# Laying the hand-written step orders of all five engines anew in an eight-core graph network kernel

### What does this kernel compute?

```python
x = _layernorm(x + _L0(x, adj, W, a))          # h = x@W (128 wide); e = leaky(f1_i + f2_j), masked; out = [softmax(e)@h, h]
x = _layernorm(x + _L1(x, adj, Wq, ..., bo))   # 8 heads of 32: softmax(mask(q@k.T / sqrt(32))) @ v, then @ Wo.T + bo
x = _layernorm(x + _L2(x, adj, W, a_src, a_dst))  # one head of 256: leaky(e_src_i + e_dst_j), masked, softmax, @ Wh
x = _layernorm(x + _L3(x, adj, ...))           # 4 heads of 256 with elu, then one head over the 1024 features with elu,
                                               # then a feed-forward net, a layer norm with gamma and beta
```

### What was edited?

The five strings of `TURNS` are replaced. Each holds the same steps of the same streams as before, the same number of each, in another order between the streams; SP has 45 steps, PE 225, ACT 337, POOL 28 and DVE 356. Since the tensor engine's string also deals the PSUM banks, those follow the new order. No instruction is added, dropped or changed, and `HEADS`, `STAGES` and all generators stay as they are.

```diff
--- before.py
+++ after.py
@@ -122,32 +122,31 @@
 
 TURNS = {
     "sp":
-        "9g0 16g1 8b0 8b1 1d0 1d1 1e0 1e1",
+        "9g0 16g1 8b0 8b1 1d0 1e0 1d1 1e1",
     "pe":
-        "2a0 1w0 1a0 1a1 1a0 1a1 1a0 2a1 3a0 1a1 2a0 2a1 1w0 3a1 2g0 1w0 2g0 1y0 1g0 3y0 3w0 1g0 1w0 1g1 1w0 1p0 1g1 "
-        "1g0 1w0 2g1 2p0 1g0 1p0 1y1 1g0 2p0 1h0 1g0 2p0 1y1 1p0 1g0 2p0 1h0 2y1 1w0 1g0 1h0 3p0 1g1 1p0 1h0 1p0 1h0 "
-        "1w0 1g1 3h0 1g1 2f0 1g1 5f0 1g1 1h1 4f0 1g1 2f0 1g1 2h1 2u0 1g1 4u0 1b0 1u0 1h1 3u0 2h1 1b0 1o0 2h1 2o0 1u0 "
-        "1f1 1u0 1f1 2u0 1f1 1b0 3f1 2o0 1f1 1o0 4u0 1o0 1f1 1b0 2o0 1f1 1o0 4f1 2o0 1c0 2u1 1c0 3u1 1c0 2u1 1b1 1c0 "
-        "1u1 1c0 2u1 1o1 1c0 1b1 2o1 1u1 2c0 2u1 1c0 1u1 1c0 1o1 1b1 1c0 2o1 4u1 1d0 1b1 1c0 2o1 1d0 2o1 1d0 2o1 1c1 "
-        "1e0 4c1 1e0 1c1 1e0 6c1 2d1 1e1 1d1 2e1",
+        "2a0 1w0 3a0 2a1 1a0 1a1 1a0 1a1 1a0 1a1 1w0 2a0 2a1 1w0 3a1 2g0 2w0 2g0 1y0 1g0 1y0 1w0 2y0 1g1 2w0 1g0 1g1 "
+        "2w0 1g0 2p0 2g1 1p0 1g0 1p0 1y1 1p0 1g0 1p0 1h0 1y1 1g0 2p0 1g0 2p0 1y1 1h0 1y1 2p0 1g0 1h0 1p0 1g1 1p0 2h0 "
+        "2p0 1g1 1w0 2h0 1g1 1h0 1g1 3f0 1g1 4f0 1h1 1f0 1g1 2f0 1h1 2f0 1g1 1f0 1h1 1g1 1h1 6u0 1b0 3u0 2h1 1u0 1h1 "
+        "1o0 1b0 1h1 2o0 1u0 2f1 3u0 1f1 1o0 1b0 2f1 2o0 1u0 1f1 1u0 1o0 1f1 2u0 1b0 2o0 6f1 3o0 2u1 1c0 1u1 1c0 4u1 "
+        "1b1 1c0 3u1 1c0 1o1 1b1 1c0 1o1 1c0 1o1 3u1 1c0 1u1 1o1 1c0 1b1 2o1 1u1 1c0 3u1 1c0 1b1 1c0 1o1 1c0 1o1 1d0 "
+        "2o1 1d0 2o1 5c1 1e0 1c1 1e0 1d0 4c1 1e0 2c1 2d1 1e1 1d1 2e1",
     "act":
-        "2a0 1w0 1a0 1a1 1a0 1a1 4a0 1a1 6a0 1a1 1a0 1a1 1a0 11a1 3g0 2y0 1g0 1y0 3g0 1y0 1g0 1w0 2g0 1g1 3g0 1p0 2g0 "
-        "1w0 1g1 3p0 6g0 1y1 2g0 2p0 1g0 1p0 2g0 2p0 1y1 2g0 1p0 1g0 1y1 1p0 1g0 1h0 3g0 1p0 1g0 1p0 1g0 2p0 2g1 1p0 "
-        "1h0 9g1 1f0 1g1 1f0 2g1 1f0 2g1 10f0 2g1 2f0 9g1 1h1 1g1 2u0 1g1 2u0 1g1 1u0 1g1 1u0 1g1 3b0 1u0 3b0 1u0 2b0 "
-        "1u0 1h1 1u0 4b0 1o0 4b0 1f1 2u0 1o0 2u0 1b0 1o0 3b0 1o0 1b0 2f1 2b0 2f1 1b0 2f1 1u0 1o0 1u0 1f1 1u0 1o0 1u0 "
-        "1o0 4b0 1f1 3b0 2f1 1b0 2f1 3o0 2f1 2o0 4u1 2c0 3u1 6b1 1u1 1c0 2b1 2u1 1c0 1o1 1c0 1b1 1c0 5b1 1c0 1b1 1c0 "
-        "1b1 3c0 1u1 3c0 1u1 1o1 1c0 2u1 2o1 4b1 1c0 1b1 1c0 2b1 1c0 1b1 1c0 4u1 1b1 1d0 4b1 1o1 2b1 2o1 1b1 1c0 1d0 "
-        "1o1 1c0 2o1 1c0 2o1 1e0 4c1 1e0 16c1 1d1 2c1 1d1 2e1",
+        "2a0 1w0 4a0 1a1 4a0 1a1 2a0 1a1 2a0 1a1 1a0 3a1 1a0 9a1 5g0 1w0 2y0 1g0 1y0 1g0 1y0 4g0 1w0 1g1 3g0 2p0 1g1 "
+        "1g0 2p0 4g0 1y1 1p0 2g0 1p0 3g0 1p0 1g0 1p0 3g0 1p0 1g0 1y1 1p0 1h0 1g0 1y1 2g0 2p0 3g0 1p0 2g1 1p0 1g1 1h0 "
+        "1g1 2p0 8g1 1f0 1g1 1f0 3g1 1f0 2g1 4f0 1g1 2f0 1g1 5f0 4g1 1h1 1f0 4g1 2u0 2g1 1u0 1g1 1u0 1g1 2u0 5b0 1u0 "
+        "2b0 1h1 1b0 3u0 1o0 7b0 1u0 1b0 1o0 1u0 1f1 2u0 1o0 1b0 1o0 4b0 1f1 3b0 1f1 1o0 1u0 1o0 1u0 1o0 2f1 2u0 1f1 "
+        "1b0 1f1 5b0 6f1 1b0 1f1 1b0 2o0 1f1 1o0 1u1 1o0 1u1 1o0 4u1 2b1 1u1 3b1 1u1 1b1 1u1 2b1 1u1 1b1 1c0 1o1 1c0 "
+        "1b1 1c0 4b1 1c0 2b1 6c0 1u1 1o1 2u1 1o1 1u1 1o1 3b1 1c0 1b1 1c0 2b1 2c0 2u1 1b1 1u1 1c0 1u1 1o1 1b1 1o1 1c0 "
+        "3b1 1o1 2b1 1c0 1b1 2c0 1b1 1c0 1b1 1d0 2c0 4o1 1d0 1o1 4c1 1e0 4c1 1e0 12c1 1d1 2c1 1d1 2e1",
     "pool":
-        "1a0 1g0 1a1 1g1 4h0 1h1 1f0 2h1 1u0 1h1 1f1 1d0 1u1 1e0 1d0 1e0 1d0 1e0 1d1 1e1 1d1 1e1 1d1 1e1",
+        "1a0 1a1 1g0 1g1 4h0 1h1 1f0 1h1 1u0 2h1 1f1 1d0 1u1 1e0 2d0 2e0 1d1 1e1 1d1 1e1 1d1 1e1",
     "dve":
-        "5a0 4a1 1a0 6g0 1a1 2g0 1a1 1g1 5g0 1g1 1g0 1g1 1y0 1g1 1g0 1g1 2g0 1g1 1g0 1g1 3g0 1g1 6g0 1g1 10g0 1h0 14g0 "
-        "1y1 3g0 1w0 3g0 1h0 1g1 1h0 5g1 1w0 4g1 1h0 4g1 1h0 1g1 1h0 1g1 3h0 2g1 4h0 2g1 1f0 7g1 1f0 1g1 1f0 2g1 2f0 "
-        "1g1 2f0 5g1 1h1 5g1 1f0 3g1 1f0 4g1 2f0 1g1 1f0 1g1 1f0 2g1 4f0 7g1 1h1 5g1 5b0 1h1 4b0 1h1 6b0 2h1 1b0 1h1 "
-        "1b0 1o0 5h1 1o0 1h1 2f1 1b0 1o0 6b0 1f1 1b0 1o0 1f1 1b0 1o0 2f1 1b0 1f1 7b0 2o0 2b0 1f1 3o0 5f1 1o0 4f1 1o0 "
-        "10b1 2c0 5b1 1o1 1b1 1c0 1o1 2c0 8b1 2o1 1c0 3b1 1o1 6b1 1o1 2b1 1o1 1b1 1o1 1d0 4o1 1d0 1c0 1c1 2d0 1c1 1e0 "
-        "1c1 1e0 1d0 1e0 1d0 1e0 1c1 1e0 1c1 1e0 1d0 1e0 1c1 1e0 1d0 1c1 1d0 1e0 1d0 1e0 6d1 2e1 1d1 1e1 1d1 5e1 2d1 "
-        "2e1",
+        "4a0 1a1 1a0 4a1 1a0 7g0 1a1 1g0 1g1 3g0 1g1 1g0 3g1 2g0 2g1 1g0 1y0 6g0 1g1 1w0 7g0 1g1 11g0 1h0 12g0 1y1 6g0 "
+        "1h0 3g1 1h0 7g1 1h0 1w0 6g1 1h0 1g1 1h0 1g1 2h0 2g1 1h0 2g1 1h0 1g1 3h0 3g1 1f0 5g1 1f0 3g1 1f0 4g1 4f0 1h1 "
+        "7g1 1f0 3g1 1f0 6g1 4f0 2g1 4f0 8g1 1h1 3b0 1h1 5b0 1h1 1b0 1h1 3b0 1h1 3b0 3h1 1o0 1b0 4h1 1o0 2b0 1f1 6b0 "
+        "1f1 2o0 2b0 1o0 1f1 2b0 1f1 3b0 3f1 1b0 1o0 1b0 1o0 1b0 1o0 1f1 2b0 6f1 1o0 3f1 3o0 17b1 3c0 2o1 4b1 1c0 1o1 "
+        "1b1 2o1 5b1 1o1 4b1 1c0 2b1 1c0 3b1 1o1 1c0 5o1 3c1 6d0 1c1 1e0 1c1 2d0 1e0 1c1 1e0 1d0 1e0 1d0 2e0 1c1 2e0 "
+        "2d1 1e0 4d1 2e1 1d1 2e1 1d1 4e1 1d1 1e0 1d1 2e1",
 }
 
 
```

### Where does the old version spend its time?

How to read it: one execution, slowest core, us unless ns; L and a number is a source line. 1 busy time by engine, 2 the same in 40 slices (tenths; PEclk the granted TensorE clock), 3 DMA queues, 4 the chain that set the end, 5 groups by cost and what they waited for, 6 DMA issues and landing times. The chain is left out here.

```text
span 352.0 us, 5002 instructions; the slowest of 8 cores (344.0 to 352.0 us)
## 1 busy us (share of the span) xinstructions
PE 312.3 (89%) x1646; PEld 217.0 (62%) x1646; DVE 211.5 (60%) x551; ACT 204.9 (58%) x467; POOL 32.7 (9%) x35
## 2 busy tenths in 40 slices
PE   8679999998995879599999989999899999997870
PEld 8659667455453547266575657578576765786650
DVE  0136565477879998986938571705456383308485
ACT  2387254469773597477548892327799484227720
POOL 0102010000020000105010000100000210011222
PEclk9889995599999699899999999999999999999997
DMA  6899005225067367567421331001341422000002
GB/s 174 276 310 291 13 2 121 49 70 118 4 153 164 86 153 166 121 137 180 102 60 41 81 81 40 0 0 28 93 93 44 103 64 58 0 0 2 0 30 89
DMA packets 29720, 31.66 MB, mean 90 GB/s; under 512 B 3840, under 2 KB 27648, under 8 KB 29312
## 3 DMA queue, kind: packets, MB, share of 16 engines
q1 hardware_dynamic: 29696, 31.35, 35.7%
HBM read 9.32 MB, written 1.05 MB: 29 GB/s over the span
## 5 line engine op out<-in xcount | busy, mean ns | idle before, releaser
L810 PE MATMUL b_ring<-ptb,whb 128*128 128x512 f32 x128 | 56.8, 594 | 1.4 <-issue 0.9
L1022 ACT ACTIVATE Zg<-Zg,GQ 128x512 f32<-128x512 f32 x48 | 34.2, 716 | 21.6 <-DVE GQ L1282 21.5
L810 PEld LDWEIGHTS b_ring<-ptb,whb 128*128 128x128 f32 x128 | 23.9, 190 | 28.1 <-issue 27.7
L1293 DVE STREAM_TRANSPOSE Sg<-Zg 128x512 f32<-128x512 f32 x56 | 36.7, 689 | 3.1 <-DMA ptg<-Sg 1.6
L1282 DVE CUSTOM_DVE_ANT_1 Zg<-s_ring,mask 128x512 f32<-128x512 f32 x48 | 30.6, 681 | 8.7 <-PE s_ring L827 8.7
L730 PE MATMUL b_ring<-W,xtb 128*128 128x258 f32 x128 | 31.3, 386 | 0.3 <-ACT Zb L991 0.2
L740 PE MATMUL s_ring<-W,ht 128*128 128x258 f32 x128 | 29.1, 381 | 0.8 <-DVE ht L1331 0.8
L730 PEld LDWEIGHTS b_ring<-W,xtb 128*128 128x128 f32 x128 | 23.4, 191 | 7.6 <-issue 1.9
L740 PEld LDWEIGHTS s_ring<-W,ht 128*128 128x128 f32 x128 | 24.0, 190 | 5.4 <-DVE ht L1331 1.0
L1268 DVE CUSTOM_DVE_ANT_1 Zb<-Zb,mask 128x512 f32<-128x512 f32 x24 | 15.2, 689 | 19.0 <-ACT Zb L991 19.0
L1047 ACT ACTIVATE ex<-ht 128x1024 f32<-128x1024 f32 x8 | 8.5, 1063 | 22.5 <-DVE ht L1367 18.3
(11 more groups left out here) (221 smaller groups left out, 606.7 us busy)
## 6 DMA issues: line engine op xcount, KB each, us to landing
ptg<-Sg SPq DMA_DIRECT2D x96, 128.0 KB, 2.7
ptb<-Sb SPq DMA_DIRECT2D x48, 128.0 KB, 2.6
W<-w_dram SPq DMA_DIRECT2D x2, 1024.0 KB, 14.0
ptb<-Sg SPq DMA_DIRECT2D x16, 128.0 KB, 2.6
xb<-x_dram SPq DMA_DIRECT2D x2, 512.0 KB, 6.6
Zb<-adj_dram SPq DMA_DIRECT2D x1, 1024.0 KB, 8.3
ht<-w3t_dram SPq DMA_DIRECT2D x1, 1024.0 KB, 10.6
whb<-w4t_dram SPq DMA_DIRECT2D x1, 1024.0 KB, 13.7
```

Source lines behind the costliest of these rows:

```text
L810: last = pe.matmul(job.bank[:, :], whb[:, h % 2, j, k * P:(k + 1) * P], back_pt("b", b, h)[:, :, :, j, :].rearrange("p a t r -> p t a r"), ...
L1022: act.activation(z, z, ACT.Exp, bias=GQ[:, q % 2, g:g + 1], scale=-1.0, accum_out=zs1[:, t, HG * m + g:HG * m + g + 1]).then_inc(probs["g" ...
L1293: dve.transpose(S[p][:, half, :, tile].rearrange("p c j r -> p c (j r)"), by_c(Z[p][:, t])).then_inc(turned(p, n, t)[0], 1)
```

### How fast was the old version?

| what | value |
|---|---|
| median of 3 runs | 354.33 us (353.46 to 354.68) |
| profiled execution, its own time | 354.15 us |
| its span, first to last instruction of the slowest core | 352.0 us |
| spans of the 8 cores | 344.0 to 352.0 us |
| PE (tensor engine) matmul busy | 312.3 us, 89% |
| DVE (VectorE) busy | 211.5 us, 60% |
| ACT (ScalarE) busy | 204.9 us, 58% |
| POOL (GpSimd) busy | 32.7 us, 9% |
| mean granted clock of PE on core 0 | 0.945 of 2.4 GHz |

### What did the forecast say?

The slowest core bounds the kernel: VectorE sets one stage, TensorE nearly fills two, waits decide front and tail, and a slow clock costs time. 354.15 - 11.0 (terms) + 0.8 (later start) + 2.5 (reserve) gave 346.5 us, range 342.0 to 353.5.

### Did it help?

The kernel now needs 2.9% less time.

The new orders take 344.17 us (343.60 to 344.50, four executions) against 354.50 us (353.46 to 355.10, four) for the kernel before: a ratio of 0.971, 95% interval 0.9682 to 0.9737, so 10.3 us or 2.9% faster. The prediction said 346.5 us, 342.0 to 353.5.

A forecast was written before the change was run, and what follows sets the result against it.

The forecast's parts named there:

- the full stretch: TensorE's nearly full stage, 164 to 300.8 us: 4.3 us at most to win back, one wait of 0.9 us counted.
- the DVE stage: 98.9 to 164 us, set by VectorE: removed waits were to give -2.0 us, ends -2.7 and +4.
- The front: Kernel start to first query projection: layer 0's projection ahead of graph 1's transposes, two more weight steps done, -2.5 us.
- The clock at the weight steps: `w0.rest` steps around graph 0's first rounds: splitting their run shortens the slowest core's half-speed time, -5.0 us, ends from -8.0.
- The new wait: Between rounds 1 and 2: too little work left while VectorE frees PSUM banks, +1.0 us, ends 0 and +1.2.
- The slower rival: Clock falls ahead of graph 0's first query projection, where two transpose and two weight steps adjoin, and again later: 357.0 us, chance 0.13.
- the last rival: Listed last, it comes out even: the waits move and none goes, 354 us, chance 0.05.
- this costs only if the chain of layer 2 becomes the longer one: VectorE-set stage: later norm steps cost only if projection, softmax, attention and norm dominate; that rival 352.5 us, chance 0.12.
- On the way: `o1.attn0`: its 0.90 us wait for moved blocks goes as its softmax precedes a 16-matmul product, -0.9 us.
- the reserve: Whole kernel: allowance for waits not walked among 225 relaid TensorE steps, +2.5 us, ends 0 and +5.
- The tail: After `c1.wh`: `d0.w2` and another feed-forward product fill waits around graph 1's last attention, -1.6 us, ends 0 and -1.9.
- The slowest core starts later: Kernel start: with clock loss evened out, a core starting later than core 0 becomes the slowest, +0.8 us.

The follow-up runs named there:

- t2: The changed kernel with three of TensorE's weight steps gathered again behind the second query/key projection: 348.05 us; mean span 343.7 us against 339.1.
- t1: The kernel before with only TensorE's weight steps 3 to 8 moved to their new places: 357.7 us against 353.0.
- s1: The kernel before with only the new order from graph 0's first query projection to its layer 1 output projection: 354.9 us; mean span 348.3 us against 348.5.
- s2: The kernel before with only the new order of the stage that VectorE sets: 358.2 us against 354.4.
- h2a: The changed kernel with the old order only from graph 0's layer 1 norm to layer 2's first steps (five TensorE steps): 345.9 us, mean span 340.7 us.
- s4: The kernel before with only the new order of the tail, `d0.w2` among its waits: 354.7 us against 354.7.
- h2: The changed kernel with the old order of the stage that VectorE sets, profiled twice: no time; mean spans 336.7 and 337.1 us against 339.1.
- h2b: The changed kernel with the old order in the VectorE-set stage except its first five TensorE steps: no time; mean span 339.2 us against 339.1.
- h3: The changed kernel with the VectorE-set stage's old order and one graph 1 value projection moved ahead of round 6: 341.9 us against 354.7 for the kernel before.

### Why was the prediction right, and where not?

The time lies 2.3 us under the forecast and within its range, and the sign was right. Stretches I and II gave 7.4 us on the slowest core where 6.5 were forecast; the full stretch gave 5.4 where 0.9 were, and the DVE stage lost 3.9 where 2.0 were to be won. These two steps missed in opposite directions, and that their sum came near is luck.

- **The front, -2.5: right in size, not in its path.** 38.66 to 37.87 with two more weight steps done (1.8 us) is -2.6. The first attention was forecast near 24.5 and came at 25.50; the weight step ahead of it was counted with 0.9 us and has 16 passes, 1.7 us. The new wait of 2.15 us for ACT's leaky ReLU was foreseen only as "banks", and some of the win came from fewer waits behind.
- **The clock at the weight steps, -5.0: right. The new wait, +1.0: right by itself, but not the only one.** The turned tile was forecast at 61 to 65 us on the slowest core; it came at 62.33 on core 1 and at 64.97 at most. The wait was forecast at about 1 us: 1.16. The cores were to lie within 4 us of each other; they lie 5.1 apart, 337.1 to 342.2. With no fall at the weight steps on most cores this was nearer to the -8.0 end, less 2.2 us of added waits: the new II takes 64.27 us at full clock, the old one took 62.10 on core 5. These 2.2 us lie over the end of +1.2; the largest wait is one that the forecast does not have, 1.79 us ahead of round 6 for round 5's maxima. The reason given, the long run of thin work, is half of it: t2 shows that gathering three steps brings the fall back, t1 that spreading them is not enough. What else of the new order holds the clock, fewer waits between the steps or the shorter way to the next large product, the runs don't separate.
- **The slower rival** did not come in the kernel after, but s1 shows its mechanism at work, one weight step away. Had the old front been kept, it would have taken all of stretch II's win. Whether transposes hold the clock up, the rule that the prediction took from the Trainium skill ("TensorE: Matmul & The Clock Gate", Part 4: PE-mode transpose), is not decided by this: two transposes stood ahead of the weight steps in both kernels. Nor does speak against the rule as the prediction has it: that row is of core 0, and on cores 3 and 7 of the same execution the clock fell at the same turned tiles (the row of core 3 stands below this list). The prediction puts the rule's case at "the last rival"; by its description that is the slower one.
- **The DVE stage, -2.0: wrong, the sign too.** It lost 3.9 us on the slowest core, 1.8 as a mean, and 2.1 alone in s2. The failed step is "this costs only if the chain of layer 2 becomes the longer one", with 0.12 for it. It was priced at +4, which is what came on the slowest core: `f0.xpose` was to be 3 to 4 us later, and was 3.7 later counted from the output projection. That this delay by itself is the loss is not shown (h2a). The forecast took DVE's few waits (2 us) for what could be won and PE's 11 us of idle time for slack. PE's idle time from `g1.round0` to `o0.attn0` was to fall under 9 us; it was 10.3 to 11.9 us over the cores before and is 12.4 to 14.8 after, on cores 1 and 3 over the 14 us that the prediction named as a sign of being wrong.
- **On the way, -0.9, and the reserve, +2.5: wrong.** The full stretch lost all of its large waits, not one: 0.54, 1.10 and 0.81 us beside the 0.90 of the earlier trace rows, and no new wait over 0.40 us came. It was worth 5.4 us, more than the 4.3 us of idle time in the earlier trace rows, because transposing steps that had been drawn out by waits inside a merged row (`u1.xpose`, `f1.xpose`, two steps each: together 2.5 and 2.1 us from their starts to those of the next steps, now 1.2 and 0.9) became short as well. The argument that a new order has unwalked waits in it was a habit, not a reading; rows 2 gave 4.3 us as the bound of a gain and I left it at one wait of it.
- **The tail, -1.6: right** (-1.3), but s4 shows that it hangs on stretch IV: behind the old one `d0.w2` covers a wait of 1.39 us, and moving it brings nothing in time.
- **The slowest core starts later, +0.8:** core 1 started 0.5 us later than core 0 before.

The row for the slower rival, core 3 of the kernel before, columns as in the earlier trace rows. PE's steps in it are a turned tile, a round and the start of the attention, and a wait of 1.32 us stands just ahead of it, so it does not decide the rule either:

```profile
126.70:130.10 3.40, 3.40 (x16) 1.50 (x14) 2.37 (x8) 3.40 (x9) 0.61 (x1) 0.50 0.57 136
```

The two misses nearly cancel: +5.9 us in the DVE stage against -4.5 and -2.5 in the full stretch.

### What carries over to other kernels?

Where two orders of the same steps can be cut at places with the same steps done, measure each stretch alone: here the mean spans moved by -1.3, -0.2, +4.3, -3.6 and -1.0 us as single changes, -1.8 in sum, and by -9.4 with all five. So measure the stretches inside the whole change too, where they stand behind the others; undoing the one that lost made the kernel faster again. A wait of the engine that is not the bound can be the slack of a chain that is: before moving a link of that chain back, walk the chain, not the busy shares. And a reserve for what was not walked needs a sign from the rows: a stretch with 4.3 us of idle time has as much to give as to lose.

### What did the runs show of the chip?

The clock fell while PE's rows show it busy without a gap. On core 0 before, 21.23 of 21.23 us are busy at a granted 0.60; in t2 19.42 of 19.42 at 0.65. The steps of these windows are 2-column products, transposes and 32-row score products, and at their end two 128x512 projections. The Trainium skill ("TensorE: Matmul & The Clock Gate", Part 1: The HAM clock gate) says that the clock follows how busy the engine has been; by the busy time of these rows it would have stayed at 2.4 GHz, so the trace disagrees with the rule read that way. Where the 2-column steps stand mattered: between the kernel after and t2 only three of them moved, with one copy by ScalarE, and the fall came back on all eight cores.

The same holds at the first projection. With three weight steps (24 passes) directly ahead of it, in s1 and t1, the clock fell there on 10 of 16 profiled cores; with two, in the kernel after, h2, h2_again, h2a, h2b and h3, on none of 48. (The front ahead of that place is the old one in s1 and t1, the new one in the others.)

The same kernel on the same chip has cores that fall and cores that don't: stretch II of the kernel before took 62.10, 65.2, 68.4 and 70.1 us on different cores, by whether the half-speed time there was 0, 6.8, 13.7 or 17.1 us. One core at full clock is therefore no sign that the program keeps it: the core that fell longest sets the time of all eight.
